# Spreading the router's weights in 32-row tiles, all three operators at once, the third into the pooled sum's PSUM bank

## The diff under test

The selection matrix becomes one tensor that is loaded as it is, in place of three with zeros in the other operators' rows. Each spread contracts over the 32 rows of its own operator and yields all 128 columns at once. The three operators of one pair of rows are issued one behind the other, into three PSUM banks; the third is `p_pool`, which `pooled` overwrites later. All spreads of a tile stand ahead of its first convolution, and wait for the pooled product of the tile before; `pooled` waits for the copy of the third weight.

```diff
-        sel = [sb(f"sel{m}", [P, QU, P], F16) for m in range(1, N_OPS)]
+        sel = sb("sel", [P, QU, P], F16)
...
-        def spread_bank(t, m):
-
-            return (3 * t + m - 1) % 2
+        def spread_bank(m):
+
+            return (p_w[0], p_w[1], p_pool)[m - 1]
...
             def op_weights(k, m):
                 act.wait_ge(pw_ready, 3 * k + m)
                 need(act, READERS[m], k)
-                nc.scalar.activation(rw[m][:], p_w[spread_bank(k % TU, m)][:], ACT.Copy,
+                nc.scalar.activation(rw[m][:], spread_bank(m)[:], ACT.Copy,
                                      scale=UNSCALE[m]).then_inc(rw_ready, 1)
...
-            def spread(n, u, t, ops):
+            def spread(n, u, t):
 
                 k = n * NT + u * TU + t
-                need(pe, rw_ready, 3 * k + ops[-1] - 2)
-                for m in ops:
-                    for g in range(QT):
-                        for b in range(B4):
-                            last = mm(p_w[spread_bank(t, m)][b * C:b * C + C, g, :],
-                                      sel[m - 1][:, t * QT + g, b * C:b * C + C], w_row[:], start=True, stop=True)
-                    last.then_inc(pw_ready, 1)
+                need(pe, rw_ready, 3 * k)
+                need(pe, pool_weighted, k)
+                for g in range(QT):
+                    for m in range(1, N_OPS):
+                        rows = slice(m * K_OP, (m + 1) * K_OP)
+                        last = mm(spread_bank(m)[:, g, :], sel[rows, t * QT + g, :], w_row[rows, :], start=True, stop=True)
+                        if g == QT - 1:
+                            last.then_inc(pw_ready, 1)
...
-                        spread(n, u, t, (1, 2))
+                        spread(n, u, t)
                         if t == 0:
                             pe.wait_ge(seams_in[0][u % 2], seams_count(n, u))
                         need(pe, out0_ready, k - 1)
                         vertical(p_v1[t], w_v1, 0, u, t).then_inc(v1_psum, 1)
...
                     if runs0:
-                        spread(n, u, t, (3,))
                         if t == 0:
                             pe.wait_ge(dil_in[u % 2], dil_count(n, u))
...
                     if runs0:
-                        need(pe, pool_weighted, k)
+                        pe.wait_ge(rw_ready, 3 * k + 3)
                         pooled(u, t).then_inc(pool_psum, 1)
```

More of the change, by code:

```diff
@@ L200, in build @@
                   (stage_sw, [w_sw[:, p_, :] for p_ in (HI, LO)])]
-        N_TAPS = 3 * len(vertical_taps()) + B4 + N_OPS - 1
-        small = [(avg_sb[:], avg), (idn[:], ident),
+        N_TAPS = 3 * len(vertical_taps()) + B4
+        small = [(avg_sb[:], avg), (idn[:], ident), (sel[:].rearrange("p q m -> p (q m)"), select),
                  (w_pool[:, 0, :], vpool), (gb1_sb[:], gb1), (gw2_sb[:], gw2t), (gb2_sb[:], gb2), (sb_sb[:], sb_),
@@ L306, in _ @@
                 sp.dma_start(dst, src).then_inc(consts_in, 16)
[L308 to L311, removed]
+            sp.wait_ge(stage_zero, 1)
             for k, b, kh in vertical_taps():
@@ L410, in _ @@
             nc.vector.memset(flat[:, 0:starts[-1]], 0.0).then_inc(stage_zero, 1)
-            for m in range(1, N_OPS):
-                nc.vector.memset(sel[m - 1][:], 0.0).then_inc(stage_zero, 1)
             init = Order(dve, init_step, 0, 30)
```

## What the kernel has to compute

```python
x = x + L0(group_norm(x))       # router over four operators
x = x + conv3x3(group_norm(x)) + bias

# L0, with x the normalized input:
logits = gate(mean(x)) + einsum('bchw,nc->bnhw', x, sw) + sb     # n = 4 operators
w = softmax(logits); keep the top 2 of 4 in each pixel; divide by their sum
out = x * w[0] + conv3x3(x, k1) * w[1] + conv3x3_dilated2(x, k2) * w[2] + avgpool3x3(x) * w[3]
```

## Baseline

| | before |
|---|---|
| time, median of 3 runs | 4610.1 us (4581.65 to 4617.18) |
| the profiled execution's own time | 4600.95 us |
| its span in the profile | 4599.1 us |
| TensorE (PE) busy | 4355.5 us, 95% |
| VectorE (DVE) busy | 4052.6 us, 88% |
| ScalarE (ACT) busy | 2889.8 us, 63% |
| GpSimd (POOL) busy | 2421.2 us, 53% |
| granted TensorE clock, mean | 0.989 |
| chain that ended last | PE 71%, DVE 19%, issue 6% |
| of it, the spreads (PE p_w L889) | 6% |

### Profiler output for the unedited kernel

One profiled execution on the slowest core, in us unless ns is written; L12 is line 12 of the kernel. 1 busy time (PEld: TensorE's weight loads), 2 busy tenths in 40 slices (PEclk: granted clock), 3 DMA queues, 4 the chain that ended last, 5 costly groups with the idle time before them and its releaser, 6 DMA issues.

```text
span 4599.1 us, 205869 instructions
## 1 busy us (share of the span) xinstructions
PE 4355.5 (95%) x86720; PEld 2449.8 (53%) x86720; DVE 4052.6 (88%) x8955; ACT 2889.8 (63%) x4719; POOL 2421.2 (53%) x2052
## 2 busy tenths in 40 slices
PE   4889999999999999999999999999999999999996
PEld 2545555555555545555555555555655555555552
DVE  7999989889898988998989898899998999888861
ACT  3566666666666666666666666666666666666654
POOL 2545555555555545555555555555555555555542
PEclk9999999999999999999999999999999999999999
DMA  6668889898898888888888898888888888887865
GB/s 191 160 152 231 240 223 241 222 240 240 228 236 229 232 216 227 239 233 227 227 235 235 219 239 211 236 230 229 239 220 237 231 236 237 232 211 198 213 164 172
DMA packets 350701, 1018.55 MB, mean 221 GB/s; under 512 B 74608, under 2 KB 93264, under 8 KB 349776
## 3 DMA queue, kind: packets, MB, share of 16 engines
q1 hardware_dynamic: 349776, 1005.30, 82.8%
HBM read 257.38 MB, written 134.22 MB: 85 GB/s over the span
## 4 chain that ended last, share of the span: by engine, by line
PE 71%; DVE 19%; issue 6%; SPq 1%; DMA 1%; ACT 1%; POOL 1%; DVEq 0%; ACTq 0%; POOLq 0%
PE p_l L898 17%; PE p_dil L908 17%; PE p_v L898 16%; PE p_pool L918 11%; PE p_w L889 6%; PE p_misc L870 2%; DVE beats L531 2%; DVE image L591 2%; DVE bst L408 2%; DVE p_v L618 2%; DVE image L607 1%; DVE rw L624 1%; DMA seams<-norm 1%; DVE rw L630 1%; DVE diff L552 1%
## 5 line engine op out<-in xcount | busy, mean ns | idle before, releaser
L801 POOL TENSOR_TENSOR norm<-scaled,norm 128x512 f16<-128x512 f32 x1024 | 1136.8, 1110 | 1823.8 <-ACT norm L722 1823.8
L759 ACT ACTIVATE rw<-p_w 128x512 f32<-128x512 f32 x1536 | 869.7, 595 | 1471.0 <-PE p_w L889 1426.3
L898 PE MATMUL p_l<-norm,w_l 128*32 128x512 f16 x9216 | 1101.1, 381 | 43.5 <-DVE image L607 22.0
L908 PE MATMUL p_dil<-dil_wins,w_v 128*32 128x512 f16 x18432 | 1117.5, 383 | 9.7 <-issue 9.7
L898 PE MATMUL p_l<-seams,w_l 128*32 128x512 f16 x9216 | 1104.0, 381 | 7.2 <-issue 7.2
L898 PE MATMUL p_v<-seams,w_v 128*32 128x512 f16 x9216 | 1102.8, 381 | 3.3 <-issue 3.3
L898 PE MATMUL p_v<-norm,w_v 128*32 128x512 f16 x9216 | 1100.0, 381 | 5.4 <-issue 5.3
L712 ACT ACTIVATE scaled<-image,coef 128x512 f32<-128x512 f32 x1024 | 829.4, 810 | 109.7 <-POOL norm L801 69.6
L722 ACT ACTIVATE norm<-image,coef 128x512 f16<-128x512 f32 x1024 | 824.8, 805 | 6.0 <-DMA seams<-norm 4.9
L808 POOL TENSOR_TENSOR base<-base,rw 128x512 f32<-128x512 f32 x512 | 662.3, 1294 | 252.8 <-DVE rw L624 252.5
L918 PE MATMUL p_pool<-seams,w_pool 128*32 128x512 f16 x6144 | 766.5, 381 | 1.1 <-issue 1.1
(11 more groups left out here) (90 smaller groups left out, 5655.2 us busy)
## 6 DMA issues: line engine op xcount, KB each, us to landing
seams<-norm SPq DMA_DIRECT2D x832, 325.0 KB, 5.5
dil_wins<-norm SPq DMA_DIRECT2D x1856, 130.0 KB, 3.5
image<-in_x SPq DMA_DIRECT2D x256, 512.0 KB, 5.8
out_y<-image SPq DMA_DIRECT2D x256, 512.0 KB, 3.9
xs<-in_x SPq DMA_DIRECT2D x468, 256.0 KB, 6.1
seams<-norm SPq DMA_DIRECT2D x192, 260.0 KB, 4.4
dil_wins<-norm SPq DMA_DIRECT2D x192, 97.5 KB, 2.9
seams<-norm SPq DMA_DIRECT2D x192, 65.0 KB, 4.1
```

The costliest lines, as they stand in the source:

```text
L759: nc.scalar.activation(rw[m][:], p_w[spread_bank(k % TU, m)][:], ACT.Copy, scale=UNSCALE[m]).then_inc(rw_ready, 1)
L801: nc.gpsimd.tensor_tensor(dst[:, :, LO, :], scaled[layer][:], dst[:, :, HI, :], ALU.subtract).then_inc(lo_ready[layer], 1)
L898: last = mm(dst[b * C:b * C + C, :, :], weights[:, kw, wp, tap * C:tap * C + C], rows, start=m == 0, stop=m == len(todo) - 1)
L908: last = mm(p_dil[b * C:b * C + C, :, :], w_v2[:, kw, wp, C * (b // 2):C * (b // 2) + C], win[:, (EVEN, ODD)[b % 2], t * QT:t * QT + QT, x ...
```

## Measured

| | before | after |
|---|---|---|
| median of 4 runs | 4612.3 us (4581.7 to 4617.2) | 4463.7 us (4454.0 to 4473.2) |
| the profiled execution's own time | 4600.95 us | 4461.04 us |
| its span | 4599.1 us | 4459.3 us |

A forecast was written before the change was run, and what follows sets the result against it. The prediction took TensorE, busy 95% of the span, as the bound. Shorter spreads less changes of form save 141 us; less 30 us for VectorE's lag, about 110 us, giving 4500 us, between 4445 and 4585.

The forecast's parts named there:

- TensorE sets the pace, so what a spread takes is on the path: Whole kernel: TensorE is busy 95% of the span, so spread time, 0.66 us per tile before, is nearly all on the path.
- 0.44 us per tile saved, three changes of form per step at 0.11 us each paid, 0.55 us per step left, 141 us in all: TensorE's spreads: 0.66 us per tile becomes 0.22 us; per step 0.88 - 0.33 = 0.55 us is left, 141 us over 256 steps.
- The way to the other side: Spreads: row tiles don't run side by side, form changes add 84 us, about 4695 us; chance of slower 0.10.
- 30 us taken off, because VectorE may now lag by only 1 us: TensorE's new wait for VectorE's pooled product: normally holds nothing, but 30 us lost at image ends and with VectorE at 88%.

## Looking back

### Why the prediction was nearly right, and which term was off

The kernel became 148.6 us faster, 4463.7 us, where 4500 us was forecast, inside the range of 4445 to 4585 us. **The main cause is that the spreads' row tiles run side by side in different rows of the array: two slots of 0.11 us in place of six.** With the same six matmuls all taken from the same 32 rows, and nothing else changed, the kernel took 4593.2 us, 129 us of the gain gone, and its undisturbed step (the lower quartile of the distances from the start of one step of two tiles to the next) was 16.87 us in place of 16.02 us. A row of the array and the partition that feeds it go together here, so these runs do not part the two.

*TensorE sets the pace, so what a spread takes is on the path.* Right: TensorE is busy 95% of the span before and 94% after, and the undisturbed step went from 16.57 to 16.02 us. Only in the first 18 steps, before the second layer begins, was nothing saved: they took 258.2 us after and 255.8 us before, and TensorE waits there for VectorE in nearly every tile. The forecast had counted the saving for all 256 steps, 10 us too much.

*0.44 us per tile saved, three changes of form per step at 0.11 us each paid, 0.55 us per step left, 141 us in all.* Right to the hundredth: 16.57 - 16.02 = 0.55 us, 140 us over the 255 distances in the trace. The price of a change of form held a second time: with the row tiles in the old order, four slots and seven changes of form more per step than before, the step was 0.31 us longer than before, where slots and changes give 0.33 us. The way to the other side, that the spreads would not run side by side and the time come out near 4695 us, did not come.

The Trainium skill, on the page "TensorEngine Tiling (Array Packing)", section "Tiling Modes", says that changing the tiling mode drains TensorE; this trace agrees so far as each change costs TensorE about 0.11 us.

*30 us taken off, because VectorE may now lag by only 1 us.* This is the term that was mis-sized. The slack of 1 us was right, and so was the wait: 79.4 us in 81 pieces. But what the steps took beyond their undisturbed length, in waits and in slots at the lower clock, came to 151 us before and 157 us after, 6 us in place of 30 (12 us lost in the first 18 steps, 6 us gained in the others). Two effects of about 40 us met, and the prediction counted one.

The first is a gain that it did not count. With the old 24 narrow matmuls in the new order and banks the kernel took 4562.5 us, 42 us less than the kernel before in the same comparison, at the same undisturbed step, and the disturbance fell from 151 to 111 us. Before, the third spread stood in the middle of the tile, and TensorE waited there for ScalarE to empty its bank: 46.0 us in 15 pieces of up to 4.5 us at the ends of images. With the spread at the start of the tile and in the pooled sum's bank these were replaced by shorter ones, 20.0 us for ScalarE and 44.0 us for VectorE's pooled product. The sum of all of TensorE's waits fell little, from 238 to 220 us; what fell was the time at the lower clock. The mean granted clock was 0.989 before and 0.996 in this kernel; at two levels, 1 and one half, that is 2 x 0.011 x 4599 = 101 us at the lower level before and 2 x 0.004 x 4555 = 36 us there. Half of such time is lost, so about 32 us of the gain are the clock's, by this estimate.

The second is the loss that the prediction feared, and it is larger than 30 us. From that kernel to the kernel after, TensorE's step gets shorter and VectorE lags more often: the wait for the pooled product grows from 44.0 us in 49 pieces to 79.4 us in 81, TensorE's waits in all from 220 to 252 us, and the time at the lower clock, by the same sum, from 36 to 71 us. The disturbance rises from 111 to 157 us, 46 us. That gain and loss nearly cancelled was luck, as far as the prediction goes.

The parts add up, by the profiled executions: 140 us from shorter steps, 6 us lost in disturbance, and 5 us less in the rest of the span ahead of the first and behind the last of these steps give 139 us; the spans differ by 139.8 us. The medians differ by 148.6 us; the rest is within the spread of the runs before, 4581.7 to 4617.2 us.

The one reordering that was tried did not take the new wait away. With VectorE's pooled product ahead of the group statistics the kernel took 4522.0 us: less wait for the product (68.6 us), but 57.4 us of wait for ScalarE in pieces of up to 4.2 us, since ScalarE in its turn waited longer for the statistics (3.91 us in place of 2.94 us at the end of one image), and a mean granted clock of 0.983. How much of the 79.4 us another order could win stays open.

### What to carry to other kernels

Matmuls that contract over only 32 rows belong in different rows of the array, with as many of them together as possible: here each change of form cost a slot of 0.11 us, so the same row tiles in two places of a tile, with more changes, gained nothing. Where the profile gives a regular step, measure the undisturbed step and the disturbance apart: the first followed from slots of 0.11 us to 0.03 us in every kernel here, while the second lay between 73 and 221 us, with how often the next engine lags and with whether a wait comes in short pieces or in one long one. A wait that a change adds should be weighed against the one that it replaces at the same place.

### What was not expected of the hardware

Matmuls of one form in different rows of the array started out of the program's order. In the kernel with a spread's matmuls issued operator by operator, a matmul into p_pool started at 2285.75 us, ahead of two that stood before it in the program and started at 2285.85 us; those two needed rows that an earlier matmul had taken at 2285.73 us. The trace shows the same order in all 512 tiles. Exchanging the loops so that two matmuls on the same rows stand one behind the other cost nothing that the interval shows (4470.2 us, ratio 0.9705, against 0.9691).

The Trainium skill, on the page "TensorE: Matmul & The Clock Gate", section "Step-by-step: what each phase is for", says that matmuls stay in program order and only weight loads are pulled ahead; for the starts that the profiler recorded here, in different rows, that does not hold.

VectorE's busy time was no measure of its work. The router's 256 instructions `top<-expo` are the same in every kernel, yet their times differ (ns: shortest, median, longest; the first line from the kernel after, the second from the one with the old narrow matmuls in the new order):

```profile
L555 DVE TENSOR_TENSOR top<-expo x256: 224/997/1255, 57.2 to 4296.0; 128x64 f32<-128x64 f32 x128
L560 DVE TENSOR_TENSOR top<-expo x256: 224/226/1259, 57.3 to 4390.4; 128x64 f32<-128x64 f32 x128
```

In the kernel after, 162 of them took about 1 us, and every one of these overlaps a GpSimd instruction in the trace; the other 94 took at most 0.23 us, and none of them does. With the old narrow matmuls in the new order 40 were long. So the rise of VectorE's busy time between these two kernels, from 3850.8 us (85% of the span) to 4129.9 us (93%), tells when its instructions met those of GpSimd, and not that it had more to do. Why they lengthen was not tested.
